# Eight buffers for the row tiles of an expert layer, a layer-norm step moved ahead of the attention, and paced row transfers inside the attention

### What does this kernel compute?

```python
x = x + 0.5 * L0_ffn(layernorm(x))      # 8 experts, top 2, every choice is kept
x = x + L0_attn(layernorm(x))           # 16 heads of 8, softmax over 512 keys, rotary positions
x = x + 0.5 * L0_ffn(layernorm(x))
x = x + 0.5 * L1_ffn(layernorm(x))      # 16 experts, top 2, 640 rows per expert at most
x = x + L1_attn(layernorm(x))           # linear attention, feature map elu(a) + 1
x = x + 0.5 * L1_ffn(layernorm(x))

# one expert layer
h = gelu(einsum('td,edp->etp', xf, W1) + b1)   # 128 -> 512
y = einsum('etp,epd->etd', h, W2) + b2         # 512 -> 128
out = weighted sum of the two chosen experts' y
```

### What does the change do?

The rings for rows and for weights are parted. `XP` has eight buffers; in the loop over tiles SyncE now issues the rows of tile `tau + 4` and the weights of tile `tau` after the same wait, the one for the output of tile `tau - 4`. Before the loop eight tiles' rows are asked for instead of four. The register loads of a tile's row and expert stood ahead of that wait; now each stands directly ahead of its own transfer, behind the wait. The eight semaphores of the input loads serve the rows too. The layer-norm step `deviations(1)` of the attention's second batch moves from the start of GpSimd's part of the attention into the loop of scatters of the expert layer before, at tile `start_of(1) + 2` = 23 of 39. In the attention, each of the eight row transfers of batches 0 to 4 of the next layer waits for a count of row maxima (`s_mr`), one step of the attention apart.

```diff
@@ -65,6 +65,7 @@
 XCHUNKS = NG
 ROUTER = E0 + GT * E0
 RING = 4
+XRING = 8
 PAIR = 2
 BLOCKS = 20
 FRONTS = 4
...
@@ -215,7 +216,7 @@
         shared = cv.at
         XR = cv([2, NT, ROW])
         WE = cv([RING, WROW])
-        XP = cv([RING, MAIN, ROW])
+        XP = cv([XRING, MAIN, ROW])
         XPT = cv([PAIR, MAIN * P])
         HT = cv([PAIR, FC, MAIN * P])
         YS = cv([BLOCKS, D])
...
@@ -352,12 +351,14 @@
 
         TILES0 = [sum(moe_of(j)["tiles"] for j in range(f)) for f in range(len(FFNS) + 1)]
 
-        def rounds(f, r):
-
-            return len(range(r, moe_of(f)["tiles"], RING))
-
-        def rounds0(f, r):
-            return sum(rounds(j, r) for j in range(f))
+        def expert_loads(f, tau):
+
+            return sum(len(range(tau % RING, moe_of(j)["tiles"], RING)) for j in range(f)) + tau // RING + 1
+
+        def row_loads(f, tau):
+
+            before = sum(len(range(tau % XRING, moe_of(j)["tiles"], XRING)) for j in range(f))
+            return (tau % XRING < XCHUNKS) + before + tau // XRING + 1
 
         def scattered0(f, r):
             return sum(scattered(j, r, moe_of(j)["tiles"]) for j in range(f))
...
@@ -381,6 +382,10 @@
         def front_of(b):
 
             return late_to(b) + 6
+
+        def sent_for(L):
+            n = sum(k in (FFN0, FFN1) and not under_attention(j) for j, k in enumerate(SUBLAYERS[:L + 1]))
+            return 16 * 2 * NT * n
 
         def hidden_chunk(S, q):
             return bank(q, 0, S * P)
...
@@ -475,7 +480,7 @@
         def _(sp):
             xs, n = x_in.rearrange("(t p) d -> p t d", p=P), NT // XCHUNKS
             for c in range(XCHUNKS):
-                sp.dma_start(X[:, n * c:n * c + n, :], xs[:, n * c:n * c + n, :]).then_inc(s_x[c], 16)
+                sp.dma_start(X[:, n * c:n * c + n, :], xs[:, n * c:n * c + n, :]).then_inc(s_rows[c], 16)
                 if c == 0:
                     rope = CL["rope_c"][0]
                     sp.dma_start(CST[:, 0:rope], cst_in[:, 0:rope]).then_inc(s_cst, 16)
...
@@ -540,28 +545,37 @@
                 S, tiles, ex = m["S"], m["tiles"], ex_in[SUBLAYERS[L] == FFN1]
                 buf = buffer_of(L)
 
-                def where(tau):
+                def row_of(tau):
                     if S == S0:
-                        row = sp.value_load(TS[tau:tau + 1, 0:1], min_val=0, max_val=E0 * REGION + SPARE - S0 * P)
-                        e = sp.value_load(ET[tau:tau + 1, 0:1], min_val=0, max_val=E0 - 1)
-                        return row, e
+                        t, n = TS, tau
+                        return sp.value_load(t[n:n + 1, 0:1], min_val=0, max_val=E0 * REGION + SPARE - S0 * P)
                     if tau < E1:
-                        return tau * REGION, tau
+                        return tau * REGION
                     if tau == E1:
                         sp.wait_ge(s_late, f - 1)
                     n = tau - E1
-                    row = sp.value_load(TS[n:n + 1, 0:1], min_val=0, max_val=(E1 - 1) * REGION + MAIN * P)
-                    e = sp.value_load(ET[n:n + 1, 0:1], min_val=0, max_val=E1 - 1)
-                    return row, e
-
-                def rows_in(r, row, S=S):
-                    sp.dma_start(XP[:, r, 0:S, :], buf[bass.ds(row, S * P), :]
-                                 .rearrange("(j p) c -> p j c", p=P)).then_inc(s_xp[r], 16)
-
-                def expert_in(r, e):
-                    sp.dma_start(WE[:, r, :], ex[bass.ds(e, 1)].rearrange("o p n -> p (o n)"))\
-                      .then_inc(s_we[r], 16)
-
+                    return sp.value_load(TS[n:n + 1, 0:1], min_val=0, max_val=(E1 - 1) * REGION + MAIN * P)
+
+                def expert_of(tau):
+                    if S == S0:
+                        t, n = ET, tau
+                        return sp.value_load(t[n:n + 1, 0:1], min_val=0, max_val=E0 - 1)
+                    if tau < E1:
+                        return tau
+                    n = tau - E1
+                    return sp.value_load(ET[n:n + 1, 0:1], min_val=0, max_val=E1 - 1)
+
+                def rows_in(tau):
+                    if tau < tiles:
+                        r, S_ = tau % XRING, size(f, tau)
+                        sp.dma_start(XP[:, r, 0:S_, :], buf[bass.ds(row_of(tau), S_ * P), :]
+                                     .rearrange("(j p) c -> p j c", p=P)).then_inc(s_rows[r], 16)
+
+                def expert_in(tau):
+                    sp.dma_start(WE[:, tau % RING, :], ex[bass.ds(expert_of(tau), 1)].rearrange("o p n -> p (o n)"))\
+                      .then_inc(s_we[tau % RING], 16)
+
+                soon = 0
                 if S == S0:
                     sp.wait_ge(s_tiles, first_kind(f) + 1)
 
...
@@ -569,28 +583,25 @@
                         end = sp.value_load(CNT[0:1, e:e + 1], min_val=e * REGION, max_val=e * REGION + TOKENS)
                         sp.dma_start(buf[bass.ds(end, S0 * P), :].rearrange("(p r) c -> p r c", p=P),
                                      FILL[:, 0:S0, :]).then_inc(s_tails, 16)
-                first = [where(r) for r in range(RING)]
-                for r in range(RING):
-                    expert_in(r, first[r][1])
+                if not soon:
+                    for tau in range(RING):
+                        expert_in(tau)
                 if S == S0:
                     sp.wait_ge(s_tails, 16 * E0 * (first_kind(f) + 1))
                 if under_attention(L):
                     for u in range(2):
                         sp.wait_ge(s_batch[u], 16 * 2 * GT * (NG // 2))
                 else:
-                    sp.wait_ge(s_disp, 16 * 2 * NT * sum(k in (FFN0, FFN1) and not under_attention(j)
-                                                         for j, k in enumerate(SUBLAYERS[:L + 1])))
+                    sp.wait_ge(s_disp, sent_for(L))
                 if f == 0:
                     sp.wait_ge(s_cleared, CLEARED)
 
-                for r in range(RING):
-                    rows_in(r, first[r][0])
-                for tau in range(RING, tiles):
-                    r = tau % RING
-                    row, e = where(tau)
+                for tau in range(soon, XRING if not soon else soon + XRING - RING):
+                    rows_in(tau)
+                for tau in range(max(soon, RING), tiles):
                     sp.wait_ge(s_yc, T0 + tau - (RING - 1))
-                    rows_in(r, row, size(f, tau))
-                    expert_in(r, e)
+                    rows_in(tau + XRING - RING)
+                    expert_in(tau)
                     if prepares(L):
                         first_stacks(tau)
                 if prepares(L):
...
@@ -655,6 +666,8 @@
             pool.memset(FILL[:, :, D:D + 1], PADDING).then_inc(s_fill0, 1)
             pool.wait_ge(s_fill0, 1)
 
+            chain(pool.memset(LN[:, 7, :], -0.5))
+
             def send(L, t, k):
                 pool.indirect_dma_start(buffer_of(L), bass.IndirectOffsetOnAxis(ap=SLOT[:, k, t:t + 1], axis=0),
                                         XR[:, k, t, :], None).then_inc(s_disp, 16)
...
@@ -696,6 +709,9 @@
                 sent = 0
                 for tau in range(tiles):
                     scatter(tau)
+                    if prepares(L) and tau == start_of(1) + 2:
+                        pool.wait_ge(s_fill, 2)
+                        deviations(1)
                     for n in range(2):
                         if carries(L) and place_of(sent // (2 * GT)) <= tau:
                             send_next(sent)
...
@@ -737,11 +753,6 @@
 
             def attention(L):
 
-                def deviations(b):
-                    cols = slice(b * GT, b * GT + GT)
-                    pool.wait_ge(s_st1, b + 1)
-                    deviation(cols).then_inc(s_rs1, 1)
-
                 def rotate(b):
                     pool.wait_ge(s_rope, 4 * b + 4)
                     pool.tensor_tensor(QF[:, :, :], QF[:, :, :], QT[:, :, :], ALU.add).then_inc(s_rot, 1)
...
@@ -752,21 +763,25 @@
 
                 pool.wait_ge(s_fill, 2)
                 pool.wait_ge(s_st1, 1)
-                chain(pool.memset(LN[:, 7, :], -0.5))
                 chain(pool.memset(SUM[:, 0], 0.0))
                 for b in range(-EARLY // 4, NG + 1):
                     if batch(b - 4):
-                        route_send(L + 1, b - 4)
+                        route_send(L + 1, b - 4, 16 * (b - 1) + 6)
                     if batch(b - 2):
                         route_rows(L + 1, b - 2)
                     if batch(b + 1) and b + 1 > 0:
                         rotate(b + 1)
-                    if batch(b + 2) and b + 2 > 0:
+                    if batch(b + 2) and b + 2 > 1:
                         deviations(b + 2)
                 route_send(L + 1, NG - 3)
                 route_send(L + 1, NG - 2)
                 route_tags(L + 1, NG - 1)
                 route_send(L + 1, NG - 1)
+
+            def deviations(b):
+                cols = slice(b * GT, b * GT + GT)
+                pool.wait_ge(s_st1, b + 1)
```

(19 more changed lines are left out.)

### Where does the old version spend its time?

One profiled execution on the slowest core, in us unless ns is written; L12 is line 12 of the kernel. 1 busy time (PEld: TensorE's weight loads), 2 busy tenths in 40 slices (PEclk: granted clock), 3 DMA queues, 4 the chain that ended last, 5 costly groups with the idle time before them and its releaser, 6 DMA issues.

```text
span 1538.3 us, 23315 instructions
## 1 busy us (share of the span) xinstructions
PE 1193.0 (78%) x7328; PEld 790.1 (51%) x7328; DVE 829.1 (54%) x2697; ACT 733.2 (48%) x1494; POOL 729.4 (47%) x968
## 2 busy tenths in 40 slices
PE   3229998689899999999619999419999656459994
PEld 3219877222232332322218888417898545448884
DVE  7602353778898799988311266542126476512224
ACT  3204443177677577767514455314444555324441
POOL 3785443312234253543543457763554166535543
PEclk9999999789999899999959999759999877579997
DMA  9237779444355344342045778433567030125586
GB/s 284 80 112 216 242 210 279 110 134 140 99 150 150 84 127 128 82 123 58 15 131 170 208 231 235 147 109 127 178 204 232 30 117 32 35 85 178 178 250 199
DMA packets 164073, 226.83 MB, mean 147 GB/s; under 512 B 20656, under 2 KB 123440, under 8 KB 163952
## 3 DMA queue, kind: packets, MB, share of 16 engines
q1 hardware_dynamic: 119152, 174.05, 38.7%
q0 software_dynamic: 18304, 37.65, 7.1%
q10 hardware_dynamic: 26496, 13.64, 3.0%
HBM read 152.81 MB, written 72.20 MB: 146 GB/s over the span
## 4 chain that ended last, share of the span: by engine, by line
PE 50%; DVE 19%; DMA 11%; POOL 9%; issue 6%; SPq 3%; ACT 2%; POOLq 0%; DVEq 0%; ACTq 0%
PE PS L1263 15%; PE PS L1273 14%; DMA arena<-dispatched 7%; DVE arena L2013 6%; POOL dispatched L659 6%; PE PS L1395 4%; PE PS L1372 4%; PE PS L1253 2%; PE PS L1358 2%; PE PS L1380 2%; DVE BST L1648 1%; DMA qk_products<-arena 1%; DMA arena<-arena 1%; PE PS L1556 1%; POOL dispatched L840 1%
## 5 line engine op out<-in xcount | busy, mean ns | idle before, releaser
L684 POOL DMA_INDIRECT expert_out<-arena x316 | 304.1, 962 | 347.4 <-issue 212.3
L914 ACT ACTIVATE arena<-PS,arena 128x256 f32<-128x256 f32 (+1 forms) x568 | 268.8, 498 | 417.2 <-PE PS L1263 405.7
L1008 ACT ACTIVATE arena<-PS 128x512 f32<-128x512 f32 x512 | 286.0, 595 | 134.5 <-PE PS L1372 132.9
L2013 DVE TENSOR_REDUCE arena<-PS 128x2 f32<-128x1024 f32 x256 | 302.7, 1219 | 23.8 <-PE PS L1382 23.1
L1273 PEld LDWEIGHTS PS<-arena 128*128 128x128 f32 x2528 | 303.7, 192 | 17.6 <-issue 4.7
L1273 PE MATMUL PS<-arena 128*128 128x128 f32 x2528 | 306.1, 275 | 3.1 <-DVE arena L1885 3.1
L1263 PE MATMUL PS<-arena 128*128 128x256 f32 (+1 forms) x1136 | 307.1, 415 | 0.0
L1885 DVE TENSOR_TENSOR arena<-PS,arena 128x256 f32<-128x256 f32 (+1 forms) x142 | 64.5, 454 | 369.4 <-PE PS L1273 369.4
L1263 PEld LDWEIGHTS PS<-arena 128*128 128x128 f32 x1136 | 211.1, 196 | 45.9 <-issue 3.6
L659 POOL DMA_INDIRECT dispatched<-arena x192 | 185.8, 968 | 81.7 <-issue 60.0
L1372 PE MATMUL PS<-arena 96*128 96x512 bf16 x512 | 172.9, 392 | 14.3 <-DMA arena<-arena 8.5
(11 more groups left out here) (245 smaller groups left out, 1230.9 us busy)
## 6 DMA issues: line engine op xcount, KB each, us to landing
arena<-experts SPq DMA_DIRECT2D x142, 578.0 KB
qk_products<-arena SPq DMA_DIRECT2D x48, 384.0 KB, 4.4
arena<-qk_products SPq DMA_DIRECT2D x64, 288.0 KB
arena<-dispatched SPq DMA_DIRECT2D x110, 129.0 KB, 2.3
dispatched<-FILL SPq DMA_DIRECT2D x32, 322.5 KB, 2.7
YC<-expert_out ACTq DMA_DIRECT2D x40, 256.0 KB, 4.6
arena<-qk_products SPq DMA_DIRECT2D x64, 128.0 KB, 5.1
arena<-dispatched SPq DMA_DIRECT2D x32, 193.5 KB, 2.7
```

Source lines behind the costliest of these rows:

```text
L684: pool.indirect_dma_start(YK, bass.IndirectOffsetOnAxis(ap=ID[:, s:s + 1], axis=0), YS[:, s, :], None).then_inc(s_yo[r], 16)
L914: act.activation(HT[:, tau % PAIR, q, 0:S * P], hidden_chunk(S, q), func, bias=WE[:, r, 2 * DFF + q:2 * DFF + q + 1]).then_inc(s_g, 1)
L1008: act.activation(PT[:, G % 2, j, k, :], bank(4 + k % 2), ACT.Exp, scale=float(1.0 / np.sqrt(HD))).then_inc(s_exp, 1)
L2013: dve.tensor_reduce(MX[:, G % 2, head:4:2, a], PS[:, 1024 * w:1024 * w + 1024].rearrange("p (a b) -> p a b", a=2), AX_X, ALU.max).then_inc ...
```

### What were the times without the change?

| | us |
|---|---|
| median of three runs (lowest, highest) | 1529.82 (1529.02, 1533.4) |
| the profiled execution's own time, and its span | 1540.13, 1538.3 |

### Faster or slower?

Change in run time: -1.8%.

| | before | after |
|---|---|---|
| median (lowest, highest; runs), us | 1531.19 (1525.0, 1543.5; 8) | 1504.22 (1498.57, 1507.38; 8) |
| ratio to before, 95% interval | | 0.9815 (0.9785 to 0.9846) |
| profiled execution's own time, span, us | 1540.13, 1538.3 | 1504.18, 1502.4 |

The change makes the kernel 27 us faster. The forecast was 1507 us. The two profiled spans differ by 35.9 us: the profiled execution of before was 9 us above its median, so differences read from this pair alone are somewhat too large.

The account below looks back on a forecast made before the run. In the expert layers TensorE was taken to set the pace, waiting for rows of tiles. Savings of 8 + 4 + 5 + 6 = 23 us, with 0 for pacing, gave 1507 us, range 1494 to 1519.

Parts of the forecast that it names:

- the start of layer 2: Expert layers: TensorE's longest row wait, 23.7 us at layer 2's start, rests on the dispatch before it and stays.
- Layers 1, 3 and 4: Row waits between tiles: 8 of 10.7 us come back in layer 1, 5 of 5.6 us in layers 3 and 4.
- Layer 2: Row waits between tiles: 4 of 7.1 us come back, as GpSimd's own queue sets the layer's end.
- The attention's start: TensorE waits 10.1 us for the first row maxima; moving batch 1's norm earlier gives back 6 us.
- The step that failed: Attention, 385 to 500 us: TensorE busy 107.32 of 115 us, so pacing row transfers removes no wait; 0 us.
- The feared delay of the rotation: Attention: paced sends delay GpSimd's rotation, ScalarE waits; with later weights also stalling, near 1536 us; slower 0.04.

### Why was the prediction right?

**The main cause is the depth of the row ring.** Asked for three tiles ahead, a tile's rows left after the output of the tile four before was copied, and TensorE wanted them one step of 3.73 us later, while the transfer took 3.3 to 4.9 us in seven of the nine late ones in the chain of layer 1, and 5.0 and 6.9 us in the two others, where the attention's first stores take the DMA engines. So TensorE waited for rows 12, 6, 3 and 4 times between tiles, 23.4 us in all, and with seven tiles ahead not once. The rings alone, without the two changes around the attention, give 1514.03 us against 1531.2: 17 of the 27 us, and 2 to 3 of these are the start of layer 2, told of below. The whole change with four row buffers instead of eight is slower than the kernel before, 1548.89 us against 1534.85 in the same series.

**Layers 1, 3 and 4 were sized right.** The forecast counted 8 us of layer 1's waits and 5 of the 5.6 us in layers 3 and 4. In this pair of traces layer 1 became 8.5 us shorter (160.1 to 151.6), layers 3 and 4 together 5.8 us (144.6 to 142.4 and 145.2 to 141.6). The mean of three kernels with the old rings less that of three with the new ones gives 9.4 and 5.3 us. That part of layer 1's gain would be lost to the weights where the first stores of the attention fill the DMA engines was right as well: 2.8 us of waits for weights came up.

**Layer 2 was most likely sized too high; the reason given held.** The forecast was 4 us of 7.1, since GpSimd's queue of scatters and sends sets the layer's end. The layer to the first output of the next took 235.0 us in the profiled run of before, 228.8 and 228.9 us in two other kernels with its ring of four, and 226.7 to 227.6 us in the three with eight. So it is about 2 us, and more where an execution with four buffers loses time as the profiled one of before did. The whole change with four row buffers took 234.5 us there, also with a fall of the clock, to 0.61. In the kernels with eight buffers the tiles themselves got faster, from 161.1 and 162.7 us to 156 or 157, but the stretch from their last output to the next layer's first became longer (from 66 and 68 us to 70 or 71), since GpSimd, which works without a pause from about the 22nd tile on, had its own queue to finish. In the profiled run of before the clock fell to 0.62 after a wait for rows of 1.94 us, which cost some 1.5 us of its 6 us more.

**The start of layer 2 was left out.** The forecast left the layer's start as it was. Before, eight register loads stood ahead of the first weights, from 789.95 to 794.3 us. The chain of before, and that of after:

```profile
794.57 0.35 SPq L562
...
796.92 7.45 DMA arena<-dispatched
```

```profile
775.17 6.52 DMA dispatched<-arena
...
782.49 2.38 DMA arena<-dispatched
```

Before, the first rows were issued 0.25 us behind the last of 2.3 MB of weights and took 7.45 us, at a DMA share of 0.97 to 1.00 from 798 to 804 us. After, each load of weights waits for one register load of its own only. The first is issued at 774.06 us, 0.7 us after the issue ahead of it has ended, where it was 4.7 us before, and the rows, issued at 782.49 when the last send had landed, take 2.38 us. From the last send to the first output it is 22.8 and 18.5 us in this pair, 21.1 to 22.8 without and 18.5 to 20.0 with the new order: 2 to 3 us. It is the order and not the depth that does it, as it is 19.8 us with the new order and four buffers.

**The attention's start was sized too high.** The forecast was 6 us, since VectorE was held until GpSimd's norm ended. It was held, and with the norm moved the first scores came 3.4 us sooner after the first maxima (29.2 to 25.8), 4.2 us when the norm alone was moved. The next in line was the load of the second group's stacks of queries and keys, issued only after the last scatter has landed (272.69 us in after). The norm alone measures a ratio of 0.9991 (0.9964 to 1.0018), so its worth is known from traces alone, and it is 2.3 us where the move was the last part added (28.4 to 26.1, with rings and without pacing).

**The step that failed: pacing the row transfers "removes no wait that TensorE shows", 0 us.** It shows such a wait, on the 4 KB rows of row maxima that SyncE moves: 8.5 us in 4 waits in before, 6.1 in 3 in after. The failed step is that I read one long stretch as busy and took busy for full speed. The stretch, from 385 to 500 us with a granted clock of 0.99, stops where a wait of 1.57 us does (500.37), and behind that wait TensorE was busy for 11 us at about half clock (0.62, 0.50 and 0.60 in three windows of 4 us).

The wait comes from crowded DMA engines. The Trainium skill, in "DMA: Bandwidth & Descriptors", section "Issuing engines are not separate DMA queues", says that transfers run on the same 16 DMA engines whichever engine issued them. This trace agrees: the rows of maxima on SyncE's queue, issued from 493.73 us on, were waited for until 500.37 us while GpSimd's sends ran, at a DMA share of 0.92 from 496 to 500 us, and with the sends spaced out this wait is gone.

In the attention's body TensorE's waits add up to 23.8 us before and 24.7 us after, no less, while its busy time fell from 395.5 to 389.3 us for the same matmuls, at a mean granted clock of 0.97 and 0.98. In the four kernels without pacing the clock fell in the later part of the body, to 0.50 to 0.63, in three of them twice, and in the four with pacing it was 0.97 or more in every window of 3.5 us from the third batch on. Pacing alone took 1526.42 us against 1531.2 (ratio 0.9954 to 0.9999), and taking it away from the change gave 1510.46 against 1504.22. The feared delay of the rotation did not show in the time.

One kernel without pacing had a wait of 1.5 us in the fourth batch without a fall of the clock, and before had one of 3.06 us for rows in layer 1 (until 243.17) without one, so such a wait can bring it down and need not. The Trainium skill, in "TensorE: Matmul & The Clock Gate", section "What's actually happening", says that "the default state is throttled, and activity releases the throttle". The fall of the granted clock right behind waits of 1.57 and 1.94 us, at 500 and at 855 us of before, agrees with it.

**The sum held because errors cancelled, and that is luck.** Too much was counted for the attention's start (6, found 2 to 4) and for layer 2 (4, found 2); nothing for the start of layer 2 (2 to 3) and for pacing (4 to 8). The forecast was 1507 us and the measured median is 1504.22.

### What carries over to other kernels?

When a compute engine waits 1 us for a transfer at every third tile, the request comes less than a step too late, and more buffers for that transfer alone take the wait away: here the tiles of 129 KB got the deeper ring, and the weights of 578 KB kept theirs. Put register loads behind a wait only where the transfer that they feed has slack; with four buffers the kernel with this order was 1% slower than the one before. Read a burst of background transfers by what waits for the smallest urgent transfer beside it, and look at the granted clock in the 10 us after each wait before calling a wait cheap.

### What did the runs show of the hardware that was not expected?

- A wait of TensorE of 1.57 us, on a transfer of 4 KB, was followed by granted clocks of 0.62, 0.50 and 0.60 in three windows of 4 us. In the middle one 16 matmuls were done, where 28 were done ahead of the wait. Other waits were followed by a fall too (1.39, 1.94, 2.49 and 2.57 us), and two were not (1.47 and 3.06 us).
- The 4 KB rows of maxima take 1.8 us in the median; with eight sends 1.27 us apart, four stack loads and a transfer of 322.5 KB beside them, TensorE had them more than 5 us after the second was issued (about 494.9 to 500.37 us).
- A register load of SyncE that takes 0.27 us delays the issue behind it by 0.57 us in all, with the moves around it (0.73 against 0.16 us).
- Between executions of one kernel the time varied by up to 1.2% (1525.0 to 1543.5 us), and one profiled span was off by 9 us. A pair of traces alone would have told 36 us for a gain of 27.
